# A language model tower: the projection's clip merged with the router's loop, and stacked split products in the shared expert

## The diff under test

The rounding, clip and residual sum move from the projection's block into the router's, which now does them batch by batch: VectorE finishes a batch (clip, residual sum, statistics) one batch ahead of the one that it normalises, and ScalarE takes the square root of one batch at a time between the tiles of two batches. The buffer of normalised tiles has eight places, not two. The routed experts' weights `wgu` and `wde` now take the memory of `pr`, and are loaded during the first half of the shared expert.

In the shared expert the 192 rows are laid as 128 and 64. The last 64 rows stand twice on the partitions: high x (partitions 0 to 63) and low x (64 to 127), against high weights in both places. Three matmuls over 128 rows, one over the 128 stacked rows and one over 64 rows make the same products as the six over 96. The input of a step comes in three loads.

```diff
-        pr = sbP("pr", [P, NT, C], F32)
+        pr = sbP("pr", [P, NT, C], F32, side="right")
+        W8 = TPB * C
+        prf = pr[:, :, :].rearrange("p a b -> p (a b)")
+        hf = h0[:, :, :].rearrange("p a b -> p (a b)")
...
-                        w = slice(q * W8, (q + 1) * W8)
-                        v.wait_ge(s_pq, q + 1)
-                        v.tensor_scalar(prf[:, w], prf[:, w], -ROUND, s(TP), ALU.add, ALU.min).then_inc(s_pc, 1)
-                        v.wait_ge(s_pc, q + 1)
-                        ch.go(v.scalar_tensor_tensor(out=hf[:, w], in0=prf[:, w], scalar=s(SP_), in1=hf[:, w],
-                                                     op0=ALU.mult, op1=ALU.add))
-                    ch.join()
 
...
                             rounded(b + 2)
-
-                    act.wait_ge(s_qp, 1)
-                    for q in range(B):
-                        w = slice(q * W8, (q + 1) * W8)
-                        act.activation(prf[:, w], prf[:, w], ACT.Identity, scale=s(IP), bias=rnd[:, 0:1]).then_inc(s_pq, 1)
-        stP.close()
         stA.close()
...
-        x2_scr = nc.dram_tensor("x2_scr", (NT // 4, CH, 2, 512), F32, kind="Internal").ap()
+        x2_scr = nc.dram_tensor("x2_scr", (NT // 4, 2, CH, 512), F32, kind="Internal").ap()
...
-        wgu = sbG("wgu", [CH, 2, E, 2 * FH], F32)
-        wde = sbG("wde", [CH, 2, E, C], F32)
-        wsh_hi = [sbG(f"wsh_hi{k}", [CH, 2, FS], F32R) for k in range(2)]
-        wsh_lo = [sbG(f"wsh_lo{k}", [CH, 2, FS], F32R) for k in range(2)]
+        wsh_hi = [sbG(f"wsh_hi{k}", [P, 2, FS], F32R) for k in range(2)]
+        wsh_lo = [sbG(f"wsh_lo{k}", [P, 2, FS], F32R) for k in range(2)]
...
-            xn = sb8("xn8", [P, 2, C], F32)
+            xn = sb8("xn8", [P, TPB, C], F32)
...
+            raw = [sb8(f"raw{k}", [P, 2, FS], F32) for k in range(2)]
...
-                    sp.dma_start(wgu[:, :, :, :].rearrange("p c e f -> p c (e f)"), wgu_e).then_inc(s_we, 16)
-                    sp.dma_start(wde[:, :, :, :].rearrange("p c e f -> p c (e f)"), wd_e).then_inc(s_we, 16)
...
-                            sp.dma_start(x2_scr[ds(b * 2 + k, 1), :, :, :].rearrange("a p c n -> p (a c) n"),
+                            sp.dma_start(x2_scr[ds(b * 2 + k, 1), :, :, :].rearrange("a c p n -> p (a c) n"),
...
-                    PER = 2 * TPB + 1
-                    with v.Fori(0, B) as b:
-                        ch = Chain(v, s_ch, b, PER)
+                    FIN, PER = 2 * TPB + 4, 2 * TPB + 5
+
+                    def finished(b, ch, seen):
+                        w = ds(b * W8, W8)
+                        v.wait_ge(s_pq, b + 1)
+                        if seen is not None:
+                            v.sem_inc(seen, 1)
+                        ch.link(v.tensor_scalar(prf[:, w], prf[:, w], -ROUND, s(TP), ALU.add, ALU.min), seen)
+                        ch.link(v.scalar_tensor_tensor(out=hf[:, w], in0=prf[:, w], scalar=s(SP_), in1=hf[:, w],
+                                                       op0=ALU.mult, op1=ALU.add), seen)
                         for u in range(TPB):
                             ch.go(v.bn_stats(bst[:, u, :], h0[:, ds(b * TPB + u, 1), :].rearrange("p a c -> p (a c)")))
-                        ch.join(s_seen)
+                        ch.join(seen)
                         for u in range(TPB):
                             ch.go(v.bn_aggr(mvb[:, u, :], bst[:, u, :]))
-                        ch.join()
-                        ch.link(v.tensor_copy(mv[:, ds(b * TPB, TPB), :], mvb[:, :, :]), s_seen)
-                        assert ch.n == PER
-                    ch = Chain(v, s_ch, B * PER)
-                    ch.link(v.tensor_scalar(mv[:, :, 1], mv[:, :, 1], EPS, None, ALU.add))
-                    v.sem_inc(s_var, 1)
-                    v.wait_ge(s_std, 1)
-                    ch.link(v.reciprocal(rstd[:, :], std[:, :]))
-                    v.wait_ge(s_ld, 32)
-                    with v.Fori(0, B) as b:
+                        ch.join(seen)
+                        ch.go(v.tensor_copy(mv[:, ds(b * TPB, TPB), 0], mvb[:, :, 0]))
+                        ch.go(v.tensor_scalar(mv[:, ds(b * TPB, TPB), 1], mvb[:, :, 1], EPS, None, ALU.add))
+                        ch.join(seen)
+                        v.sem_inc(s_var, 1)
+
+                    def normalised(b, ch, seen):
+                        v.wait_ge(s_std, b + 1)
+                        ch.link(v.reciprocal(rstd[:, ds(b * TPB, TPB)], std[:, ds(b * TPB, TPB)]), seen)
                         for u in range(TPB):
 
                             v.wait_ge(s_tr, b * TPB + u + 1)
                             v.sem_inc(s_seen, 1)
-                            v.tensor_scalar(xn[:, u % 2:u % 2 + 1, :], h0[:, ds(b * TPB + u, 1), :],
+                            v.tensor_scalar(xn[:, u:u + 1, :], h0[:, ds(b * TPB + u, 1), :],
                                             mv[:, ds(b * TPB + u, 1), 0:1].rearrange("p a c -> p (a c)"),
                                             rstd[:, ds(b * TPB + u, 1)], ALU.subtract, ALU.mult).then_inc(s_xn, 1)
+                    ch = Chain(v, s_ch)
+                    finished(0, ch, None)
+                    normalised(0, ch, None)
+                    finished(1, ch, None)
+                    first = ch.n
+                    assert first == FIN + PER, (first, FIN, PER)
+                    with v.Fori(1, B - 1) as b:
+                        ch = Chain(v, s_ch, b * PER + first - PER)
+                        finished(b + 1, ch, s_seen)
+                        normalised(b, ch, s_seen)
+                        assert ch.n == PER, (ch.n, PER)
+                    ch = Chain(v, s_ch, (B - 2) * PER + first)
+                    normalised(B - 1, ch, None)
+                    v.wait_ge(s_ld, 32)
...
                 @block.tensor
                 def _(pe):
                     pe.wait_ge(s_ld, 32)
-                    pe.sem_inc(s_tr, 2)
+                    pe.sem_inc(s_tr, TPB)
...
-                                ins = pe.transpose(tps[u % 2][:, c, 0:P], xn[:, u % 2, c * CH:(c + 1) * CH], ident[:, :])
+                                ins = pe.transpose(tps[u % 2][:, c, 0:P], xn[:, u, c * CH:(c + 1) * CH], ident[:, :])
...
-                    act.wait_ge(s_var, 1)
-                    act.activation(std[:, :], mv[:, :, 1], ACT.Sqrt).then_inc(s_std, 1)
-                    with act.Fori(0, B) as b:
+                    act.wait_ge(s_rnd, 1)
+
+                    def rounded(b):
+                        w = ds(b * W8, W8)
+                        act.activation(prf[:, w], prf[:, w], ACT.Identity, scale=s(IP), bias=rnd[:, 0:1]).then_inc(s_pq, 1)
+
+                    def deviations(b):
+                        act.wait_ge(s_var, b + 1)
+                        act.activation(std[:, ds(b * TPB, TPB)], mv[:, ds(b * TPB, TPB), 1], ACT.Sqrt).then_inc(s_std, 1)
+
+                    def tiles(b):
                         def logits(u):
...
-                            act.wait_ge(s_tr, b * TPB + u + 3)
+                            act.wait_ge(s_tr, b * TPB + u + TPB + 1)
...
+                    rounded(0)
+                    rounded(1)
+                    deviations(0)
+                    rounded(2)
+                    with act.Fori(0, B - 3) as b:
+                        tiles(b)
+                        deviations(b + 1)
+                        rounded(b + 3)
+                    for b in range(B - 3, B):
+                        tiles(b)
+                        if b + 1 < B:
+                            deviations(b + 1)
                     act.wait_ge(s_ex, 1)
                     act.activation(tmp[:, 1, :, :], tmp[:, 0, :, :], ACT.Exp).then_inc(s_exd, 1)
...
+        stP.close()
+        stW = ExitStack()
+        sbW, _, _ = alloc(stW)
+        wgu = sbW("wgu", [CH, 2, E, 2 * FH], F32, side="right")
+        wde = sbW("wde", [CH, 2, E, C], F32, side="right")
...
                 sb9, ps9, _ = alloc(st)
-                xT = sb9(f"xT9{half}", [CH, 2, 512], F32)
-                xlo = [sb9(f"xlo{half}{k}", [CH, 2, 512], F32R) for k in range(2)]
-                xhi = [sb9(f"xhi{half}{k}", [CH, 2, 512], F32R) for k in range(2)]
+                xT = sb9(f"xT9{half}", [P, 2, 512], F32)
+                xlo = [sb9(f"xlo{half}{k}", [P, 512], F32R) for k in range(2)]
+                xhi = [sb9(f"xhi{half}{k}", [P, 2, 512], F32R) for k in range(2)]
                 sil = [sb9(f"sil{half}{k}", [P, 512], F32) for k in range(2)]
                 RING = 2 * ST
+                HP = P // 2
                 hid = sb9(f"hid{half}", [P, RING, 512], F32)
...
                             if step:
 
-                                sp.wait_ge(s_xl, 2 * (steps + step))
-                            sp.dma_start(xT[:, :, :], x2_scr[half * HALF + step, :, :, :]).then_inc(s_x, 16)
+                                sp.wait_ge(s_xl, 3 * (steps + step))
+                            src = x2_scr[half * HALF + step, :, :, :].rearrange("c p n -> (c p) n")
```

(61 more changed lines are left out.)

## What the kernel has to compute

```python
def _layernorm(x, axis=-1, eps=1e-05):
    m = jnp.mean(x, axis=axis, keepdims=True)
    v = jnp.var(x, axis=axis, keepdims=True)
    return (x - m) / jnp.sqrt(v + eps)
...
def fq_act(x, bits=BITS_A):
    xmin = x.min()
    xmax = x.max()
    scale = jnp.maximum((xmax - xmin) / (2.0 ** bits - 1.0), 1e-08)
    zp = jnp.round(-xmin / scale)
    q = jnp.clip(jnp.round(x / scale) + zp, 0.0, 2.0 ** bits - 1.0)
    return ((q - zp) * scale, scale)
...
# attention's end: out is (8, 1024, 192)
out = jnp.einsum('bnc,mc->bnm', out, pw) + proj_b
out, _ = fq_act(out)
...
# ffn: 8 routed experts (top 2, hidden 192) and one shared (hidden 768)
probs = jax.nn.softmax(x @ router_w, axis=-1)
gates, idx = jax.lax.top_k(probs, TOPK_ROUTED)
...
shared = jax.nn.silu(x @ ws_gate) * (x @ ws_up) @ ws_down
alpha = jax.nn.sigmoid(x @ sg_w + sg_b)
return alpha * shared + (1.0 - alpha) * routed
...
h = _L0_tok_ref(x, mask_BS_i2_0, ...)
h = h + _L0_attn_ref(_layernorm(h, axis=-1), ...)
h = h + _L0_ffn_ref(_layernorm(h, axis=-1), ...)
```

## Baseline

| what | us |
|---|---|
| median of 3 executions (lowest, highest) | 5075.62 (5074.92, 5076.45) |
| the profiled execution's own time | 5073.89 |
| its span | 5071.8 |
| TensorE busy, of the span | 4129.9 |
| VectorE busy, of the span | 4310.9 |
| projection's rounding on ScalarE (L1475), 8 of 128x1536 | 12.6 |
| its clip on VectorE (L1400), 8, mean of one | 1.015 |
| its residual sum on VectorE (L1402), 8, mean of one | 1.818 |
| gate and up products (L1818), one matmul of 512 columns, mean over 1152 as modelled | 0.39 to 0.41 |
| weight load of one (L1818) | 0.19 |
| `hid` on VectorE (L1887), mean of one, 6 a step | 0.687 |
| `xhi` and `xlo` on VectorE (L1857, L1859), one each a step | 0.700 and 1.222 |
| gathered rows added (L1874, L1877), mean of one, 16 a step | 0.413 and 0.423 |
| table load on ScalarE (L1709), once | 1.28 |

### One profiled run, no edit

How to read it: one execution, slowest core, us unless ns; L and a number is a source line. 1 busy time by engine, 2 the same in 40 slices (tenths; PEclk the granted TensorE clock), 3 DMA queues, 4 the chain that set the end, 5 groups by cost and what they waited for, 6 DMA issues and landing times. The chain is left out here.

```text
span 5071.8 us, 76652 instructions
## 1 busy us (share of the span) xinstructions
PE 4129.9 (81%) x17358; PEld 1602.9 (32%) x17359; DVE 4310.9 (85%) x8556; ACT 3404.8 (67%) x3515; POOL 2023.4 (40%) x2005
## 2 busy tenths in 40 slices
PE   3477878787588888888888888888888526999999
PEld 1121111111122222222222222222222126876678
DVE  7868999999799999999999999999999884435555
ACT  2275444444499999999999999999999633111111
POOL 4001222222255555555555555555555330720045
PEclk9985555555555555555555555555555555999999
DMA  3021000000033333333333333333333215212233
GB/s 58 7 50 31 7 7 7 7 7 7 13 82 78 78 82 78 78 82 78 79 81 78 78 82 78 79 81 78 81 80 78 65 42 163 94 58 77 77 105 93
DMA packets 914561, 325.03 MB, mean 64 GB/s; under 512 B 829109, under 2 KB 900959, under 8 KB 914207
## 3 DMA queue, kind: packets, MB, share of 16 engines
q1 hardware_dynamic: 893000, 283.40, 23.5%
q0 software_dynamic: 21504, 40.93, 3.0%
HBM read 61.52 MB, written 61.36 MB: 24 GB/s over the span
## 5 line engine op out<-in xcount | busy, mean ns | idle before, releaser
L1126 PE MATMUL scp<-st 16*128 16x512 f16 x1536 | 790.5, 616 | 302.2 <-ACT a L1170 168.5
L1215 DVE SCALAR_TENSOR_TENSOR ex<-rem,sc,pw 128x1024 f32<-128x1024 f32 x768 | 978.9, 1275 | 47.4 <-ACT rem L1161 43.3
L1056 POOL TENSOR_SCALAR pw<-halv 128x1024 int16<-128x1024 f16 x768 | 802.0, 1044 | 540.2 <-DVE halv L1240 332.5
L1112 PE MATMUL rem<-lev,ident 128*128 128x512 f16 x1536 | 952.2, 620 | 53.4 <-POOL halv L1065 30.0
L1113 PE MATMUL rem<-halv,mident 128*128 128x512 f16 x1536 | 973.8, 634 | 0.0
L1179 ACT ACTIVATE ex<-ex,esum 128x1024 f32<-128x1024 f32 x768 | 838.0, 1145 | 0.0
L1161 ACT ACTIVATE rem<-rem,sc 128x1024 f32<-128x1024 f32 x768 | 819.7, 1076 | 20.8 <-PE rem L1113 13.3
L1192 ACT ACTIVATE rat<-ex 128x2048 uint16<-128x2048 f32 x384 | 733.7, 1911 | 19.5
L1065 POOL TENSOR_SCALAR halv<-lev,sc 128x1024 f16<-128x1024 f16 x384 | 457.6, 1192 | 678.8 <-PE rem L1113 448.9
L804 ACT ACTIVATE dab<-sdf 128x1024 f32<-128x1024 f32 x384 | 392.9, 1023 | 498.0 <-PE sdf L782 498.0
L1205 DVE TENSOR_SCALAR a<-scp,sc,nbst 128x1024 int16<-128x1024 f32 x480 | 641.0, 1336 | 95.3 <-PE scp L1126 93.8
(11 more groups left out here) (279 smaller groups left out, 5494.5 us busy)
## 6 DMA issues: line engine op xcount, KB each, us to landing
xs_scr<-zero SPq DMA_DIRECT2D x17, 768.0 KB, 6.7
xr<-xs_scr SPq DMA_DIRECT2D x136, 96.0 KB, 1.9
ys_scr<-yo SPq DMA_DIRECT2D x136, 96.0 KB, 1.6
qk_scr<-qk SPq DMA_DIRECT2D x128, 48.0 KB, 1.8
st<-qk_scr SPq DMA_DIRECT2D x96, 64.0 KB, 2.0
st<-qk_scr POOLq DMA_DIRECT2D x96, 64.0 KB, 2.6
trb<-rmu SPq DMA_TRANSPOSE x384, 3.7
x_scr<-xT SPq DMA_DIRECT2D x16, 384.0 KB, 3.5
```

The costliest lines, as they stand in the source:

```text
L1056: g.tensor_scalar(pw2[m][:, t, :], halv[m][:, t, :], -128.0, 128.0 * (127 + 1024), ALU.mult, ALU.add).then_inc(s_p, 1)
L1112: pe.matmul(rem[t][:, cs], ident16[:, :], lev[m % 2][:, t, cs], start=True, stop=False)
L1126: ins = pe.matmul(scp[:, c * 512:(c + 1) * 512], stage[u][:, 0, q * P:(q + 1) * P], stage[u][:, 1, c * 512:(c + 1) * 512], start=True, sto ...
L1215: v.scalar_tensor_tensor(out=ex[m][:, t, :], in0=rem[t][:, :], scalar=s(KAPPA), in1=pw2[m][:, t, :].bitcast(BF16), op0=ALU.add, op1=ALU.mu ...
```

## On the chip

The kernel needs nearly the same time, 0.42% more.

The kernel takes 5096.20 us (median of 6, 5092.33 to 5100.54), and the one before took 5074.89 us in the same runs: a ratio of 1.0042, with a 95% interval of 1.0029 to 1.0055. It is slower, by 21 us. The profiled execution has a span of 5092.0 us.

A forecast was written before the change was run, and what follows sets the result against it. TensorE was taken to bound the shared expert and the router's tile loop, both wholly on the path to the end. Gains of 43.5 + 30 us, less a few, made about 70 us: 5006 us, range 4986 to 5032.

The forecast's parts named there:

- Five products of the same 512 columns should take 5/6: Shared expert, TensorE-bound: a group falls from 1.36 to 1.13 us, so 192 x 0.227 = 43.5 us go.
- The strongest way to slower: Shared expert: 64-row product exposes two 0.19 us weight loads, group 1.51 us; merged loop gains nothing; 5106 us; slower chance 0.03.
- The merged loop: about 30 us: Projection's tail and router: clip, residual, statistics and tiles in one loop, ending near 4232 instead of 4262, about 30 us less.
- A cycle of 12 us: Merged loop, from the second batch on: tiles 9.7 us, about 1 us drain, then deviations, reciprocal and first normalised tile.
- the second batch at 4150: Merged loop: the second batch waits for two batches of VectorE work, until about 4150.
- the end of the loop near 4232: Merged loop: after the second batch, six cycles of 12 us and a last of 10 end near 4232.
- ScalarE loaded its table once before the loop: Merged loop: less of the gain is left if the square root makes ScalarE reload its table in every batch.
- The expert weights load beside this stage, with a step's slack: Shared expert: the routed experts' weights load beside it with a step's slack; no cost was put in the sum.
- Less a few us for three loads: Shared expert: three loads in place of one ahead of each half, with contention, take a few us off the gain.

## Afterwards

### Why the prediction was wrong

The prediction was 5006 us, with a range of 4986 to 5032: 70 us less, of which 44 were to come from five products in place of six and 30 from the merged loop. Measured were 5096.2 us, 21 more.

**The main cause.** The change replaces six 96-row matmuls a group by five, one of them over 64 rows among four over 128, and TensorE does not load weights ahead across a change between 64 and 128 rows. Each group makes that change twice, and takes 1.56 us where five products at the pace of the old ones would take 1.13 and the six took 1.36. Over 192 groups that is 82 us, more than the 44 that the dropped product gives. With the 64-row product widened to 128 rows by zero weights, nothing else changed, the kernel took 5013.9 us in place of 5096.2, and a group 1.13 us. With the two 64-row products of a gate and an up group put side by side, which halves the changes, it took 5058.1 us and a pair of groups 2.69 us in place of 3.12. With 96 rows instead of 64 it took 5017.7 us and a group 1.16.

The Trainium skill has the rule, in "TensorEngine Tiling (Array Packing)", section Tiling Modes: "Mode switching requires drain: Changing tiling mode (not just tile) drains the TensorE", with row tiles of 128, 64 and 32. The traces agree in what can be seen: the loads on both sides of the 64-row product begin only with their own matmuls, and 96 rows, which is none of those tiles, behaves nearly as 128. That it is a drain, rather than another stop with the same length, is the Trainium skill's word and not shown by a run.

**"Five products of the same 512 columns should take 5/6."** This is the step that failed. It took the 0.227 us of a product from a row of six equal shapes and carried it to a mix of shapes. It holds where the shapes are alike to TensorE: a group took 1.13 us, as forecast, with 128 rows throughout. With that one step mended the kernel took 5013.9 us, inside the predicted range, so this step accounts for the miss.

The trace of the kernel before did have a mix of row counts, not in this stage but in attention, where float16 products over 16 rows stand between ones over 128, at a granted clock of 0.5:

```profile
1929.64 1.34 DVE L1205 TENSOR_SCALAR a<-scp,sc,nbst 128x1024 int16<-128x1024 f32 x1 [0.45 <-PE scp L1126]
...
1930.36 0.63 PE L1112 MATMUL rem<-lev,ident 128*128 128x512 f16 x1
1930.36 0.15 PEld L1113 LDWEIGHTS rem<-halv,mident 128*128 128x128 f16 x1 [0.28 <-issue]
1930.78 0.63 PE L1113 MATMUL rem<-halv,mident 128*128 128x512 f16 x1
...
1931.34 0.12 PEld L1126 LDWEIGHTS scp<-st 16*128 16x128 f16 x2 [0.84 <-DVE a L1205]
1931.35 1.03 PE L1126 MATMUL scp<-st 16*128 16x512 f16 x2
```

From one 128-row product to the next it is 0.42 us, with the weights loaded a whole product ahead. From the last of them to the 16-row product it is 0.57, and the load begins only with its own matmul, although `a`, which it had to wait for, was done at 1930.98, 0.36 us before. The prediction did not use these rows. They show the late load; the price of a 64-row float32r product they do not give.

**The strongest way to slower.** The prediction's rival named this very mechanism, an exposed weight load of 0.19 us on each side of the 64-row product, and priced a group at 1.51 us; 1.56 was measured. The chance of slower was put at 0.03, and no row was given for it or against it, so 44 us of the forecast gain hung on an untested assumption. The rival was also tied to the merged loop gaining nothing, which gave 5106 us. That this lies near the 5096 measured is in part luck: with the loop's 27 us kept, its own price gives about 5076 (an estimate: 5074.9 + 192 x 0.15 - 27.4). The rest is the group at 1.56, 10 us more, and some 10 us that the shared expert lost besides.

**The merged loop: about 30 us.** The prediction expected this much from taking clip, statistics and tiles batch by batch in one loop. Right in mechanism and nearly in size. From the quantiser's end to the router's last instruction it is 27.4 us less. A cycle of 12 us was forecast and 11.8 measured, the second batch at 4150 and 4154.0 measured, the end of the loop near 4232 and 4234.8 measured. ScalarE loaded its table once before the loop, not in every batch. The 4 us on the second batch are VectorE's, while GpSimd was splitting the shared weights: its residual sum took 4.67 us and not 1.82, over a GpSimd subtraction of 4.01 us, and a copy of the statistics 1.94 and not 0.17. With the merged loop and the moved load of the experts' weights, and the six products kept, the kernel took 5056.4 us, 19 less than before: the loop's gain, less 7.6 us that the first half of the shared expert then loses, and 2.4 us by which its profiled execution was late ahead of the loop.

**"The expert weights load beside this stage, with a step's slack."** This put the cost of moving that load at nothing, and it was not. What had no slack were the rows that GpSimd scatters at the same time: VectorE waited up to 7.7 us for one to land before it could reuse its buffer, stood in front of `hid`, and TensorE waited 2.7 us for that (4.9 us with six products, 6.1 with five of 128 rows), with the granted clock at 0.83 from 4300 to 4310 us, after the wait, where it had been 1.00 in the 10 us before. In the kernel before, the longest such wait of VectorE was 2.2 us. With the weights loaded in pieces, one expert at a time, the wait was gone and the half 2.3 us shorter, in one execution of each.

**"Less a few us for three loads."** The input of a step comes in three loads in place of one, and the first step of a half waits for it. Of a size with what was seen: from the second half's first load to its first product it is 7.1 us (4861.6 to 4868.7) where it was 5.4.

Of the second half's 22.9 us, 19.2 are the groups (96 x 0.20) and 1.7 the later first product. Another 1.8 are in its first five groups, which took 13.0 us in place of 10.3, where 5 x 0.20 would be 1.0: the granted clock was 0.50 from 4870 to 4880 us and 0.68 before, and more of these groups ran at half clock.

What remains open: of the first half's 25.2 us, 19.2 are the groups and 2.3 the weights' load, by the run with pieces. The other 3.7 were not taken apart. Nor was it looked into why the kernel with 128 rows throughout gained 20.6 us in the second half but 13.2 in the first, where 21.8 a half were forecast; TensorE's 6.1 us of waiting for the scattered rows are part of that.

### What to carry to other kernels

A matmul's price is that of its neighbours' shapes as well: before a small product is put among full ones, look through the whole profile, other stages too, for rows with such a mix, and where there are none, treat the pace as unknown and not as the known one with a small risk. On TensorE here rows of zeros were free and a change from 128 rows to 64 was not, so pad the odd product to its neighbours' row count, or put the odd ones side by side. When a large load is moved next to a stage, ask which small transfers of that stage have buffers waiting for them, and send it in pieces.

### What the runs showed of the hardware

- A change from 128 rows to 64 and back costs 0.43 us of TensorE's time at full clock (1.56 against 1.13 us a group), and the 64-row product saves nothing by its fewer rows (a pair of groups with two of them side by side takes 2.69 us, which is ten products at 0.227 and one such change).
- At half clock the same change costs 0.60 us (groups of 2.73 against 2.13 us).
- In attention, at half clock, a float16 product over 16 rows started 0.57 us after a 128-row one, where two 128-row ones are 0.42 us apart, and its weight load began 0.01 us before it.
- 96 rows among 128 cost 0.03 us a group (1.16 against 1.13).
- A residual sum of 128x1536 on VectorE, with two inputs in SBUF, took 4.67 us in place of 1.82 while GpSimd subtracted two SBUF tiles. The Trainium skill, in "SBUF — State Buffer", section "SBUF: two separate sides", says that VectorE and GpSimd share one pair of ports and that the holder blocks the other for a whole instruction; the row fits that, since the sum began 0.96 us after GpSimd's and ended 1.6 us after it (4149.17 and 4147.55).
- A load of 3.4 MB took the DMA engines' busy share to 0.94, at 241 GB/s, and VectorE then waited up to 7.7 us for the scatter of one tile's rows to land.
